# Attention output product: two scaled fp16 parts and six matmuls in one piece, in place of two fp32 matmuls in two pieces

## The chip, the cores and the metric

One NeuronCore of one Trainium2 chip runs the whole kernel. A time is device microseconds (us) of one execution; the profile is one further execution, read with the hardware profiler. Five engines run their own instruction streams and meet at semaphores: TensorE (PE in the rows, PEld for its weight loads), VectorE (DVE), ScalarE (ACT), GpSimd (POOL), and SyncE (SP), which issues the DMAs.

## The reference

Batch 4, sequence 2048, width 256, 16 heads of width 16, all in fp32. With `xn = layernorm(x)`:

```
q, k, v = xn @ w_q.T, xn @ w_k.T, xn @ w_v.T          (split into 16 heads)
attn    = softmax(q @ k.T / 4) @ v                      (per batch and head)
out     = x + concat(attn) @ w_o.T + mxfp4(xn) @ mxfp4(weight).T + bias
```

`mxfp4` rounds blocks of 32 values to a four-bit grid with one power-of-two scale per block. The change concerns `concat(attn) @ w_o.T` alone.

## The kernel before

**Preamble (about 0 to 278 us).** `x` comes in 16 chunks of 512 rows. Each chunk is normalised, turned, projected to q, k and v; q and k go to DRAM as two fp16 parts, the values stay in SBUF as fp32 (`vall`, with a column of ones per head). The scale of a row of `w_v` (a power of two) is taken off there and put onto the rows of the fp32 output weights `wo` (POOL, L500). Pieces of work on the FP4 weights (`weight0` to `weight3`, DVE) are put into chunks 1 to 4. SP stores the four parts of a chunk in order (`store_part`, L364) and then loads a later chunk, so that whatever SP waits for holds the chunk loads behind it.

**Main loop: 64 heads (batch times head), g = 0 to 63.** A head has 16 key tiles t. In each, for four query quarters j, PE makes scores (L911) into one of three PSUM banks that are used in a ring, and ACT takes their exponentials to `probs` (L703). Beside each score matmul PE makes the row scores of a later head (L801) into `ps_m`, and DVE takes their maxima (L1111); 1024 columns are one maximum. After every second quarter PE multiplies `probs` of the tile two before with `vall` (L876, fp32, four queries side by side). So the work goes by half tiles: two scores, two row scores, one set of value products.

The order of all of this is written out by hand. `ring_plan()` lists every use of the three banks in the order of time, each use waiting for the one three before it in the list; and five more pieces stand in each head at fixed turns (t, j), each in PE's stream and each with a copy in ACT's:

- `TILE_TURN` (2, 1): the quantised tile `f_qs` of POOL is turned (L886).
- `QUANT` (4, 1): six bf16 matmuls of 128x128 by 128x256 (L894); ACT copies the result to `f_quant` (L714).
- `SHIFT_TURN` (11, 1): the negated row maxima of the next head are turned (L815); ACT copies, SP stores them.
- `FIRST` (12, 1) and `SECOND` (15, 1), in the 48 heads from g = 16 on: one fp32 matmul each of 128x128 by 128x256, `a_tile[:, k] @ wo[:, k]` for k = 0 and 1 (L901), each into a bank of the ring, and ACT copies them to `f_first` (L720) and `f_second` (L724).

POOL's stream in a head: bias and residual, the add of `f_quant` (L559), the split of the shift (L509 to L513), in heads from 16 on the product `a_tile = a_raw * a_inv` (L565), then `quantise(g + 1)` (L522 to L544), then the adds of the two half products (L577, L581), after which SP stores the 128 rows of the output. Output tile f = g - 16 is made in head g, 16 heads behind; the last batch is done in a tail (`project`, L967), from `a_tail` and the fp32 `wo`. In head 60 SP issues large loads for that tail behind the store of the shift, in head 61 POOL multiplies them (L568, L570, between L565 and `quantise`), and POOL's last product of this kind (L585) stands behind the last L581.

`pe.wait_ge(s_wp, 1)` at chunk `FILL_CHUNK` = 5 makes PE wait for `weight3` before that chunk's projection.

Of the kernel before, what the change touches and what calls it, by code (L numbers as in the profile page):

```python
# [46 lines left out]
V_UNIT = X_UNIT * 2.0 ** V_EXP  # L47
# [13 lines left out]
TILE_TURN, QUANT, SHIFT_TURN, FIRST, SECOND = (2, 1), (4, 1), (11, 1), (12, 1), (15, 1)  # L61


def ring_plan():

    uses = []
    for g in range(NG):
        for t in range(KB):
            for j in range(NJ):
                uses.append((g, "score", t, j))  # L70
                for at, what in ((TILE_TURN, "tile"), (QUANT, "quant")):
                    if (t, j) == at:
# [3 lines left out]
                for at, what in ((FIRST, "first"), (SECOND, "second")):  # L76
                    if (t, j) == at and g >= H:
                        uses.append((g, what, 0, 0))
# [6 lines left out]
def build(nc, x, w_rows, woT, weight, bias, delta_w, delta_act, out):  # L85
# [5 lines left out]
    sums_dram = nc.dram_tensor("sums", [NG, S], F32).ap()  # L91
    inverse_dram = nc.dram_tensor("inverses", [NG, S], F32).ap()

    with ExitStack() as ctx:
# [20 lines left out]
        wo = sb("wo", [P, KK, D])  # L115
        bias_b = sb("bias_b", [P, D])
# [45 lines left out]
        f_second = sb("f_second", [P, D])  # L162
# [8 lines left out]
        a_tile = sb("a_tile", [P, KK, P])  # L171
        o_tile = sb("o_tile", [P, D])
# [52 lines left out]
        s_wos = sem("out_weights_scaled")  # L225
        s_ones = sem("key_ones_ready")
# [53 lines left out]
        s_x0 = sem("first_half_product_ready")  # L280
        s_x0e = sem("first_half_product_copied")
        s_fs = sem("f_sum_ready")
        s_xm = sem("second_half_product_ready")
        s_x1e = sem("second_half_product_copied")
        s_xe = sem("out_tile_ready")
        s_an = sem("attn_tile_normalised")
# [21 lines left out]
        def ring_wait(pe, g, what, t, j):  # L308
# [13 lines left out]
            elif kind == "first":  # L322
                pe.wait_ge(s_x0e, user - H + 1)
            else:
                pe.wait_ge(s_x1e, user - H + 1)
# [6 lines left out]
        def _(sp):  # L332
# [7 lines left out]
            for dst, src in ((w_raw, weight.rearrange("(o p) i -> p o i", p=P)),  # L340
# [4 lines left out]
                sp.dma_start(dst, src).then_inc(s_w, 16)  # L345

# [25 lines left out]
            for n in range(NCH):  # L372
# [4 lines left out]
                for j in range(4):  # L377
                    store_part(n, j)
                    if n >= CPB and (n - CPB) % 2 == 0 and early < SLOTS:
# [4 lines left out]
                        load_part(early, early, j)  # L384
                    if n == NCH - 1 and j == 1:
# [27 lines left out]
            def head(g):  # L413
# [60 lines left out]
        def _(pool):  # L474
# [23 lines left out]
            pool.wait_ge(s_qs, 10)  # L498
# [52 lines left out]
            def head(g):  # L551
# [48 lines left out]
        def _(act):  # L600
# [51 lines left out]
            act.wait_ge(s_qs, 10)  # L652
# [12 lines left out]
            for n in range(NCH):  # L665
# [19 lines left out]
                if n == 0:  # L685
                    factors()
            low(NCH - 1, 3)
# [9 lines left out]
            def head(g):  # L697
                for t in range(KB):
                    for j in range(NJ):
# [533 lines left out]
```

## Time and profile before

| | us |
|---|---|
| median of 3 runs | 2764.41 |
| lowest, highest | 2759.23, 2767.10 |
| the profiled execution | 2764.78 |
| its span on the core, first to last instruction | 2762.9 |

| engine | busy us | share of the span |
|---|---|---|
| PE | 2652.4 | 96% |
| DVE | 2471.1 | 89% |
| ACT | 2432.2 | 88% |
| POOL | 861.8 | 31% |

The busy time of PE counts modelled ends of pipelined matmuls; what PE needs for a piece of work is read from the starts of the instructions. A row of a timeline gives the start, the length, the engine, the line, what it writes and reads, how many were merged, and in brackets how long the engine had been idle and what ended that. The granted TensorE clock is 1.00 of full speed (2.4 GHz) from 892 to 2710 us.

### The profile page before, as it was taken

How to read it: one execution, taken by the hardware profiler on the slowest of the kernel's cores; microseconds unless marked ns; L12 is line 12 of the kernel's file. 1: busy time of each engine (PE TensorE's matmuls, PEld its weight loads, DVE VectorE, ACT ScalarE, POOL GpSimd, SP SyncE). 2: the span in 40 equal slices, each digit the busy share in tenths (PEclk: the TensorE clock that was granted, in tenths of full speed). 3: DMA queues.
4: the chain of work that ended last, by engine and by line, in shares of the span. 5: the costliest groups of instructions: out<-in, count | busy, mean ns of one | idle time of the engine just before them, and what ended most of it. 6: DMA issues, size and time to landing. Idle time of an engine off the chain costs nothing.

```text
span 2762.9 us, 64436 instructions
## 1 busy us (share of the span) xinstructions
PE 2652.4 (96%) x26384; PEld 749.0 (27%) x26384; DVE 2471.1 (89%) x2453; ACT 2432.2 (88%) x4669; POOL 861.8 (31%) x1380
## 2 busy tenths in 40 slices
PE   6778999999999999999999999999999999999988
PEld 3334222222222222222222222222222222222223
DVE  5555999999999999999999999999999999999971
ACT  4444999999999999999999999999999999999986
POOL 2111323333223333233332333323332333323341
PEclk9889999999999999999999999999999999999999
DMA  3332011011111111111111111111111111111201
GB/s 117 115 115 86 23 33 33 24 28 33 31 33 33 35 39 42 44 40 33 38 45 44 39 33 39 45 44 39 32 40 44 44 37 35 41 44 42 71 21 55
DMA packets 126525, 124.91 MB, mean 45 GB/s; under 512 B 42171, under 2 KB 109115, under 8 KB 125751
## 3 DMA queue, kind: packets, MB, share of 16 engines
q1 hardware_dynamic: 126231, 120.80, 15.7%
q8 instruction: 208, 3.41, 0.5%
q14 instruction: 86, 0.70, 0.1%
HBM read 85.59 MB, written 34.46 MB: 43 GB/s over the span
## 4 chain that ended last, share of the span: by engine, by line
PE 88%; ACT 5%; DMA 3%; DVE 2%; issue 1%; POOL 1%; SPq 0%; POOLq 0%; DVEq 0%; ACTq 0%
PE ps_o L876 40%; PE ps_s L911 36%; PE ps_m L801 3%; ACT probs L703 3%; PE ps_s L901 2%; PE ps_s L766 2%; DMA probs<-x 2%; PE ps_s L894 2%; ACT o_raw L693 1%; PE ps_m L784 1%; PE ps_s L886 1%; DVE bn L1047 1%; DMA sums<-o_raw 1%; DVE maxes L1111 0%; DVE a_tail L1072 0%
## 5 line engine op out<-in xcount | busy, mean ns | idle before, releaser
L1111 DVE TENSOR_REDUCE maxes<-ps_m 128x1 f32<-128x1024 f32 x2048 | 2354.0, 1214 | 137.0 <-PE ps_m L801 137.0
L703 ACT ACTIVATE probs<-ps_s 128x512 f32<-128x512 f32 x4096 | 2215.9, 596 | 133.8 <-PE ps_s L911 102.8
L801 PE MATMUL ps_m<-kop,qop 48*128 48x512 f16 x4096 | 1255.9, 383 | 45.2 <-DVE maxes L1111 40.5
L876 PE MATMUL ps_o<-probs,vall 128*17 128x256 f32 x16384 | 1273.1, 385 | 0.0
L911 PE MATMUL ps_s<-qop,kop 50*128 50x512 f16 x4096 | 1248.3, 382 | 19.3 <-ACT probs L703 16.8
L911 PEld LDWEIGHTS ps_s<-qop,kop 50*128 50x128 f16 x4096 | 258.7, 93 | 912.6 <-ACT probs L703 768.8
L876 PEld LDWEIGHTS ps_o<-probs,vall 128*17 128x17 f32 x16384 | 280.3, 95 | 760.6 <-issue 385.5
L801 PEld LDWEIGHTS ps_m<-kop,qop 48*128 48x128 f16 x4096 | 241.5, 94 | 87.0 <-DVE maxes L1111 65.9
L509 POOL TENSOR_SCALAR shift_unit<-negmax 128x16 f32<-128x16 f32 x64 | 13.0, 204 | 673.6 <-DVE negmax L1122 673.6
L559 POOL TENSOR_TENSOR f_sum<-f_sum,f_quant 128x256 f32<-128x256 f32 x48 | 34.7, 723 | 516.4 <-ACT f_quant L714 516.4
L628 ACT ACTIVATE split<-ps_s 128x512 f16<-128x512 f32 x64 | 38.2, 597 | 94.7 <-PE ps_s L766 94.7
L766 PE MATMUL ps_s<-a_tail,w_split 128*128 128x512 f16 x384 | 104.7, 413 | 15.7 <-DVE a_tail L1072 9.4
L491 POOL TENSOR_SCALAR a_tail<-probs,params 128x256 f32<-128x256 f32 x64 | 35.5, 569 | 204.1 <-DVE params L1059 190.3
L559 POOL TENSOR_TENSOR y_tail<-f_sum,f_quant 128x256 f32<-128x256 f32 x16 | 11.6, 724 | 234.0 <-ACT f_quant L714 234.0
L581 POOL TENSOR_TENSOR o_tile<-f_sum,f_second 128x256 f32<-128x256 f32 x48 | 34.9, 727 | 151.2 <-ACT f_second L724 151.1
L1047 DVE BATCH_NORM_STATS2 bn<-probs 128x6 f32<-128x256 f32 x64 | 22.5, 414 | 61.5 <-DMA probs<-x 61.5
L534 POOL TENSOR_SCALAR f_c<-f_c 128x256 f32<-128x256 f32 x64 | 69.4, 1084 | 0.0
L536 POOL TENSOR_SCALAR f_c<-f_c 128x256 f32<-128x256 f32 x64 | 68.4, 1069 | 0.0
L537 POOL TENSOR_SCALAR f_c<-f_c 128x256 f32<-128x256 f32 x64 | 68.4, 1069 | 0.0
L901 PE MATMUL ps_s<-wo,a_tile 128*128 128x256 f32 x192 | 67.1, 431 | 0.0
L766 PEld LDWEIGHTS ps_s<-a_tail,w_split 128*128 128x128 f16 x384 | 36.4, 103 | 67.7 <-issue 23.1
L894 PE MATMUL ps_s<-w_parts,f_qT 128*128 128x256 bf16 x384 | 53.0, 274 | 0.0
(133 smaller groups left out, 1198.9 us busy)
## 6 DMA issues: line engine op xcount, KB each, us to landing
qop<-parts SPq DMA_DIRECT2D x384, 64.0 KB, 2.2
kop<-parts SPq DMA_DIRECT2D x384, 64.0 KB, 2.2
parts<-split SPq DMA_DIRECT2D x64, 256.0 KB, 2.2
probs<-x SPq DMA_DIRECT2D x16, 512.0 KB, 3.9
f_x<-x SPq DMA_DIRECT2D x64, 128.0 KB, 2.2
attn<-o_raw SPq DMA_DIRECT2D x252, 32.0 KB, 1.7
a_raw<-attn SPq DMA_DIRECT2D x48, 128.0 KB
a_inv<-inverses SPq DMA_DIRECT2D x96, 64.0 KB
```

Source lines behind the costliest of these rows:

```text
L534: pool.tensor_scalar(f_c2[:], f_c2[:], HALF_STEP, -HALF_STEP, ALU.add, ALU.add).then_inc(s_fp, 1)
L536: pool.tensor_scalar(f_c4[:], f_c4[:], ONE_STEP, -ONE_STEP, ALU.add, ALU.add).then_inc(s_fp, 1)
L537: pool.tensor_scalar(f_c6[:], f_c6[:], TWO_STEP, -TWO_STEP, ALU.add, ALU.add).then_inc(s_fp, 1)
L703: act.activation(probs[:, (KB * g + t) % PROBS, j], score_bank(g, t, j), ACT.Exp, scale=SCALE).then_inc(s_pr, 1)
L766: mm = pe.matmul(projection_bank(n, j), w_split[:, w, k, j * P:(j + 1) * P], xT[:, n % 2, xp, k], start=(i == 0), stop=(i == len(products) ...
L801: mm = pe.matmul(bank, qop[MAX_ROW:MAX_ROW + KR, s, tile * P:(tile + 1) * P], kop[MAX_ROW:MAX_ROW + KR, s, (2 * p + c) * QC:(2 * p + c + 1 ...
L876: mm = pe.matmul(ps_o[32 * j:32 * j + VE, cols], value_rows(g, t), probs[:, (KB * g + t) % PROBS, j, cols], start=(t == 0 and half == 0), ...
L894: mm = pe.matmul(sum_bank(g, "quant"), f_qT[:, k], w_parts[:, w, k], start=(k == 0 and w == 0), stop=(k == KK - 1 and w == 2))
L901: pe.matmul(sum_bank(g, what), a_tile[:, k], wo[:, k], start=True, stop=True).then_inc(done, 1)
L911: pe.matmul(score_bank(g, t, j), kop[0:KS, u, t * P:(t + 1) * P], qop[0:KS, u, j * QC:(j + 1) * QC], start=True, stop=True).then_inc(s_sc, 1)
L1047: dve.bn_stats(bn[:, t], x_in[:, n % 2, t]).then_inc(s_st, 1)
L1111: dve.tensor_reduce(maxes[:, par, tile, p:p + 1], ps_m[:, bank], AX.XY, ALU.max).then_inc(s_mx, 1)
```

## The change

The tile `a_tile` is split on POOL into a high fp16 part and the fp16 rest; the output weights are scaled by one power of two, taken from their largest value, and split in the same way in the preamble. PE makes high x high, high x low and low x high for both halves k, six fp16 matmuls into one bank, at one turn `OUT` (13, 1); ACT copies the sum once, with the scale back. POOL's two adds become one. In `row_scales` one small DVE step is added (the values keep a further factor of 64, and `wo` loses it), and what waits for it waits for count 11 in place of 10.

```diff
-V_UNIT = X_UNIT * 2.0 ** V_EXP
+A_EXP = 6
+V_UNIT = X_UNIT * 2.0 ** (V_EXP - A_EXP)
...
-TILE_TURN, QUANT, SHIFT_TURN, FIRST, SECOND = (2, 1), (4, 1), (11, 1), (12, 1), (15, 1)
+TILE_TURN, QUANT, SHIFT_TURN, OUT = (2, 1), (4, 1), (11, 1), (13, 1)
...
+            def spread_amax():
+
+                sp.wait_ge(s_oa, 1)
+                sp.dma_start(o_amax_dram.rearrange("(p a) -> p a", a=1), o_amax[:]).then_inc(s_oas, 16)
+                sp.wait_ge(s_oas, 16)
+                sp.dma_start(o_amaxes[:], o_amax_dram.rearrange("(a n) -> a n", a=1).to_broadcast([P, P])
+                             ).then_inc(s_oal, 16)
...
+                    if n == 2 and j == 2:
+                        spread_amax()
...
-                    sp.wait_ge(s_an, f)
+                    if f:
+                        sp.wait_ge(s_an, 3 * f)
...
                     pool.wait_ge(s_al, 3 * 16 * (f + 1))
-                    pool.wait_ge(s_xm, f)
+                    if f:
+                        pool.wait_ge(s_xo, f)
                     pool.tensor_tensor(a_tile[:], a_raw[:], a_inv[:], ALU.mult).then_inc(s_an, 1)
+                    pool.wait_ge(s_an, 3 * f + 1)
+                    pool.tensor_copy(a_split[:, 0], a_tile[:]).then_inc(s_an, 1)
+                    pool.wait_ge(s_an, 3 * f + 2)
+                    pool.tensor_tensor(a_split[:, 1], a_tile[:], a_split[:, 0], ALU.subtract).then_inc(s_an, 1)
...
-                    pool.wait_ge(s_x0e, f + 1)
-                    pool.tensor_tensor(f_sum[:], f_sum[:], f_first[:], ALU.add).then_inc(s_fs, 1)
-                    pool.wait_ge(s_fs, f + 1)
-                    pool.wait_ge(s_tst, 16 * f)
-                    pool.wait_ge(s_x1e, f + 1)
-                    pool.tensor_tensor(o_tile[:], f_sum[:], f_second[:], ALU.add).then_inc(s_xe, 1)
+                    if f:
+                        pool.wait_ge(s_tst, 16 * f)
+                    pool.wait_ge(s_xoe, f + 1)
+                    pool.tensor_tensor(o_tile[:], f_sum[:], f_first[:], ALU.add).then_inc(s_xe, 1)
...
+                if n == FILL_CHUNK - 2:
+                    act.wait_ge(s_oa, 5)
+                    act.activation(wo_split[:, 0].rearrange("p k n -> p (k n)"), wo[:].rearrange("p k n -> p (k n)"),
+                                   ACT.Copy, scale=o_scale[:, 0:1]).then_inc(s_ow, 1)
...
-                        if (t, j) == FIRST and g >= H:
-                            act.wait_ge(s_x0, g - H + 1)
-                            act.wait_ge(s_fs, g - H)
-                            act.activation(f_first[:], sum_bank(g, "first"), ACT.Copy).then_inc(s_x0e, 1)
-                        if (t, j) == SECOND and g >= H:
-                            act.wait_ge(s_xm, g - H + 1)
-                            act.wait_ge(s_xe, g - H)
-                            act.activation(f_second[:], sum_bank(g, "second"), ACT.Copy).then_inc(s_x1e, 1)
+                        if (t, j) == OUT and g >= H:
+                            act.wait_ge(s_xo, g - H + 1)
+                            if g > H:
+                                act.wait_ge(s_xe, g - H)
+                            act.activation(f_first[:], sum_bank(g, "out"), ACT.Copy, scale=o_scale[:, 1:2]
+                                           ).then_inc(s_xoe, 1)
...
-            def half_product(g, what, k, done):
-                ring_wait(pe, g, what, 0, 0)
-                pe.wait_ge(s_an, g - H + 1)
-                pe.matmul(sum_bank(g, what), a_tile[:, k], wo[:, k], start=True, stop=True).then_inc(done, 1)
+            def out_product(g):
+                ring_wait(pe, g, "out", 0, 0)
+                pe.wait_ge(s_an, 3 * (g - H + 1))
+                products = [(k, a, w) for k in range(KK) for a, w in ((0, 0), (0, 1), (1, 0))]
+                for m, (k, a, w) in enumerate(products):
+                    mm = pe.matmul(sum_bank(g, "out"), a_split[:, a, k], wo_split[:, w, k],
+                                   start=(m == 0), stop=(m == len(products) - 1))
+                mm.then_inc(s_xo, 1)
...
+            def out_amax():
+
+                dve.wait_ge(s_wos, KK)
+                dve.tensor_reduce(o_amax[:], wo[:].rearrange("p k n -> p (k n)"), AX.X, ALU.max,
+                                  apply_absolute_value=True).then_inc(s_oa, 1)
+
+            def out_scales():
+
+                dve.wait_ge(s_oal, 16)
+                dve.tensor_reduce(o_top[:], o_amaxes[:], AX.X, ALU.max).then_inc(s_oa, 1)
...
+            def low_out():
+
+                dve.wait_ge(s_ow, 1)
+                dve.scalar_tensor_tensor(wo_split[:, 1].rearrange("p k n -> p (k n)"),
+                                         wo[:].rearrange("p k n -> p (k n)"), o_scale[:, 0:1],
+                                         wo_split[:, 0].rearrange("p k n -> p (k n)"), ALU.mult, ALU.subtract
+                                         ).then_inc(s_owl, 1)
...
                 if 0 < n < FILL_CHUNK:
+                    if n == 1:
+                        out_amax()
+                    if n == FILL_CHUNK - 2:
+                        out_scales()
+                    if n == FILL_CHUNK - 1:
+                        low_out()
                     (weight0, weight1, weight2, weight3)[n - 1]()
```

After its reduction `out_scales` has five small integer steps of DVE on one or two columns, each behind the one before but for one pair. PE waits for `low_out` once, ahead of the main loop.

## Rows read from the trace of the kernel before

**Rows 1.** The profile's page, chain that ended last, share of the span by engine.

```profile
PE 88%; ACT 5%; DMA 3%; DVE 2%; issue 1%; POOL 1%; SPq 0%; POOLq 0%; DVEq 0%; ACTq 0%
```

**Rows 2.** Weight loads of L894, by shape: count | busy us, mean ns | idle before.

```profile
L894 PEld LDWEIGHTS ps_s<-w_parts,f_qT 128*128 128x128 bf16 x384 | 32.3, 98 | 30.1 <-ACT probs L703 27.1
```

**Rows 3.** Instructions on tile f_quant, 280 to 2600 us: durations, first and last start.

```profile
L559 POOL TENSOR_TENSOR f_sum<-f_sum,f_quant x45: 721/723/728, 891.7 to 2586.9; 128x256 f32<-128x256 f32 x45
L559 POOL TENSOR_TENSOR y_tail<-f_sum,f_quant x16: 721/724/728, 291.9 to 854.2; 128x256 f32<-128x256 f32 x16
```

**Rows 4.** Timeline of PE in head 19 (996 to 1035 us), first scores of half tiles.

```profile
1004.25 0.39 PE L911 MATMUL ps_s<-qop,kop 50*128 50x512 f16 x1
...
1005.34 0.39 PE L911 MATMUL ps_s<-qop,kop 50*128 50x512 f16 x1
...
1007.20 0.39 PE L911 MATMUL ps_s<-qop,kop 50*128 50x512 f16 x1
...
1024.32 0.39 PE L911 MATMUL ps_s<-qop,kop 50*128 50x512 f16 x1
...
1026.04 0.39 PE L911 MATMUL ps_s<-qop,kop 50*128 50x512 f16 x1
```

**Rows 5.** Waits of DVE and of ACT, 891 to 2560 us; timeline of DVE, head 19.

```profile
DVE maxes L1111 <- PE ps_m L801: 66.9, 216, 0.5
...
ACT probs L703 <- PE ps_s L911: 70.8, 216, 0.5
...
1009.17 9.07 DVE L1111 TENSOR_REDUCE maxes<-ps_m 128x1 f32<-128x1024 f32 x8
...
1026.71 6.88 DVE L1111 TENSOR_REDUCE maxes<-ps_m 128x1 f32<-128x1024 f32 x6 [0.33 <-PE ps_m L801]
```

**Rows 6.** Timeline of POOL in head 19, and of PE in head 20.

```profile
1019.28 0.72 POOL L565 TENSOR_TENSOR a_tile<-a_raw,a_inv 128x256 f32<-128x256 f32 x1
1020.00 0.55 POOL L522 TENSOR_SCALAR f_xn<-f_x,params 128x256 f32<-128x256 f32 x1
...
1029.02 0.62 POOL L544 TENSOR_TENSOR f_qs<-f_c,params 128x256 bf16<-128x256 f32 x1
...
1039.81 0.28 PE L886 MATMUL ps_s<-identb,f_qs 128*128 128x128 bf16 x2
```

**Rows 7.** Preamble: DVE, ACT, PE; SP's waits, 50 to 110 us; a small store's landing.

```profile
47.32 0.18 DVE L994 TENSOR_SCALAR w_pow<-w_amax 128x16 f32<-128x16 f32 x1
...
53.65 1.40 DVE L1047 BATCH_NORM_STATS2 bn<-probs 128x6 f32<-128x256 f32 x4 [5.39 <-DMA probs<-x]
...
74.45 0.68 DVE L1021 TENSOR_TENSOR y_tail<-y_tail 128x512 f32<-128x512 f32 x1
...
76.24 0.60 ACT L628 ACTIVATE split<-ps_s 128x512 f16<-128x512 f32 x1 [3.91 <-PE ps_s L766]
...
89.23 1.98 PE L766 MATMUL ps_s<-a_tail,w_split 128*128 128x512 f16 x6 [4.19 <-DVE w_parts L1041]
...
SPq L364 <- ACT split L633: 44.6, 14, 7.0
...
inverses<-o_recip SPq DMA_DIRECT2D x63, 8.0 KB, 1.9
```

**Rows 8.** Timelines of SP and POOL in head 61, of PE in head 62.

```profile
2632.62 0.34 SPq L402 DMA_DIRECT2D o_sum<-sums  x1
...
2664.92 0.62 POOL L544 TENSOR_TENSOR f_qs<-f_c,params 128x256 bf16<-128x256 f32 x1
...
2666.47 0.29 PE L886 MATMUL ps_s<-identb,f_qs 128*128 128x128 bf16 x2
```

**Rows 9.** Timeline of the tail, POOL and DVE.

```profile
2736.76 4.54 POOL L585 TENSOR_TENSOR a_tail<-a_tail,vall 48x2048 f32<-48x2048 f32 x1
...
2740.11 0.25 DVE L1198 RECIPROCAL o_inv<-o_turn 128x16 f32<-128x16 f32 x1
...
2741.96 0.62 POOL L595 TENSOR_TENSOR split<-o_turn,o_inv 128x256 f32<-128x256 f32 x1
```

More of the change, by code:

```diff
@@ L75, in ring_plan @@
                     uses.append((g, "shift", 0, 0))
-                for at, what in ((FIRST, "first"), (SECOND, "second")):
-                    if (t, j) == at and g >= H:
-                        uses.append((g, what, 0, 0))
+                if (t, j) == OUT and g >= H:
+                    uses.append((g, "out", 0, 0))
     return {use: (n % BANKS, uses[n - BANKS] if n >= BANKS else None) for n, use in enumerate(uses)}
@@ L115, in build @@
         wo = sb("wo", [P, KK, D])
+        wo_split = sb("wo_split", [P, 2, KK, D], F16)
+        o_amax = sb("o_amax", [P, 1])
+        o_amaxes = sb("o_amaxes", [P, P])
+        o_top = sb("o_top", [P, 1])
+        o_bits = sb("o_bits", [P, 3], I32)
+        o_scale = sb("o_scale", [P, 2])
         bias_b = sb("bias_b", [P, D])
@@ L171, in build @@
         a_tile = sb("a_tile", [P, KK, P])
+        a_split = sb("a_split", [P, 2, KK, P], F16)
         o_tile = sb("o_tile", [P, D])
@@ L225, in build @@
         s_wos = sem("out_weights_scaled")
+        s_oa = sem("out_weight_amax_step")
+        s_oas = sem("out_weight_amax_stored")
+        s_oal = sem("out_weight_amax_loaded")
+        s_owb = sem("out_scale_bits_ready")
+        s_ow = sem("out_weight_high_part_ready")
+        s_owl = sem("out_weight_low_part_ready")
         s_ones = sem("key_ones_ready")
@@ L321, in ring_wait @@
                 pe.wait_ge(s_she, user + 2)
-            elif kind == "first":
-                pe.wait_ge(s_x0e, user - H + 1)
             else:
-                pe.wait_ge(s_x1e, user - H + 1)
+                pe.wait_ge(s_xoe, user - H + 1)
         def tail_banks():
@@ L651, in _ @@
                 high_x(0, k)
-            act.wait_ge(s_qs, 10)
+            act.wait_ge(s_qs, 11)
             act.wait_ge(s_wn, 16)
@@ L716, in head @@
                             copy_shift(g + 1)
-                        if (t, j) == FIRST and g >= H:
-                            act.wait_ge(s_x0, g - H + 1)
-                            act.wait_ge(s_fs, g - H)
-                            act.activation(f_first[:], sum_bank(g, "first"), ACT.Copy).then_inc(s_x0e, 1)
-                        if (t, j) == SECOND and g >= H:
-                            act.wait_ge(s_xm, g - H + 1)
-                            act.wait_ge(s_xe, g - H)
-                            act.activation(f_second[:], sum_bank(g, "second"), ACT.Copy).then_inc(s_x1e, 1)
+                        if (t, j) == OUT and g >= H:
+                            act.wait_ge(s_xo, g - H + 1)
[3 more added lines that the diff above has]
+                                           ).then_inc(s_xoe, 1)
             for g in range(NG):
@@ L932, in head @@
                         transpose_shift(g + 1)
-                    if (t, 1) == FIRST and g >= H:
-                        half_product(g, "first", 0, s_x0)
-                    if (t, 1) == SECOND and g >= H:
-                        half_product(g, "second", 1, s_xm)
+                    if (t, 1) == OUT and g >= H:
+                        out_product(g)
                     if t == 2 and g:
@@ L1089, in row_scales @@
                 dve.wait_ge(s_qs, 7)
+                dve.tensor_scalar(r_bits[:, 4:6], r_bits[:, 4:6], -1.0, 254.0 + V_EXP, ALU.mult, ALU.add).then_inc(s_qs, 1)
                 dve.tensor_scalar(r_bits[:, 0:2], r_half[:], 127.0 + W_EXP, None, ALU.add).then_inc(s_qs, 1)
                 dve.tensor_scalar(r_bits[:, 2:4], r_half[:], -1.0, 127.0 + W_EXP, ALU.mult, ALU.add).then_inc(s_qs, 1)
-                dve.wait_ge(s_qs, 9)
+                dve.wait_ge(s_qs, 10)
                 dve.tensor_scalar(row_scale[:].bitcast(I32), r_bits[:], 23, None, ALU.logical_shift_left).then_inc(s_qs, 1)
-                dve.wait_ge(s_qs, 10)
+                dve.wait_ge(s_qs, 11)
                 dve.tensor_tensor(w_row[:, 0:4], w_row[:, 0:4], row_scale[:, 0:4].unsqueeze(2).to_broadcast([P, 4, D]),
@@ L1106, in low_weights @@
                                   w_split[:, 0, :, 2 * D:WD], ALU.subtract).then_inc(s_wlo, 1)
+            def out_amax():
[5 more added lines that the diff above has]
+                dve.tensor_reduce(o_top[:], o_amaxes[:], AX.X, ALU.max).then_inc(s_oa, 1)
+                dve.wait_ge(s_oa, 2)
+                dve.tensor_scalar(o_bits[:, 2:3], o_top[:].bitcast(I32), 23, None, ALU.logical_shift_right
+                                  ).then_inc(s_oa, 1)
+                dve.wait_ge(s_oa, 3)
+                dve.tensor_scalar(o_bits[:, 2:3], o_bits[:, 2:3], 254.0, V_EXP + 1.0, ALU.min, ALU.max).then_inc(s_oa, 1)
+                dve.wait_ge(s_oa, 4)
+                dve.tensor_scalar(o_bits[:, 0:1], o_bits[:, 2:3], -1.0, 254.0 + V_EXP, ALU.mult, ALU.add
+                                  ).then_inc(s_owb, 1)
+                dve.tensor_scalar(o_bits[:, 1:2], o_bits[:, 2:3], -float(V_EXP), None, ALU.add).then_inc(s_owb, 1)
+                dve.wait_ge(s_owb, 2)
+                dve.tensor_scalar(o_scale[:].bitcast(I32), o_bits[:, 0:2], 23, None, ALU.logical_shift_left
+                                  ).then_inc(s_oa, 1)
+                dve.wait_ge(s_oa, 5)
+            def low_out():
[4 more added lines that the diff above has]
+                                         ).then_inc(s_owl, 1)
             def take_max(unit, par, tile, p, bank):
```

21 lines of the change are left out of this document (9 added, 12 removed).

## Prediction

> **What bounds the kernel now.** First the chain of work that ended last: 88% of it is PE, 5% ACT, 2% DVE [rows 1]. So a microsecond taken out of PE's stream counts, as long as no other engine holds PE back there. The reader is to see an engine that sets the pace, not one that is merely busy.
>
> Second, the pace of whole heads, from the add of `f_quant`, which comes once a head. In the 16 heads without output products the first and the last stand at 291.9 and 854.2 us: 562.3 / 15 = 37.49 us a head. In the 45 heads with them it is (2586.9 - 891.7) / 44 = 38.53 us [rows 3]. The two fp32 products therefore cost 1.04 us a head, and that is all the main loop could give if they became free: 48 x 1.04 = 50 us.
>
> Third, where that microsecond lies. PE's timeline repeats half tile by half tile: 1004.25 to 1005.34 is a plain one, 1.09 us. The half tile with the six bf16 matmuls of `QUANT` is 1005.34 to 1007.20, 1.86 us; that with `FIRST` is 1024.32 to 1026.04, 1.72 us [rows 4]; `SECOND` repeats it. So `QUANT` pushes PE back by 0.77 us and each fp32 product by 0.63, the pair by 1.26.
>
> Fourth, why 1.26 us of PE cost only 1.04. DVE needs 9.07 / 8 = 1.134 us for the maximum of a half tile, more than PE's 1.09; after a long undisturbed stretch DVE holds PE back by 0.04 us a half tile, and an insertion in PE's stream lets DVE catch up. Insertions leave it idle: 66.9 us in 216 waits, 0.33 us of it behind `FIRST` [rows 5]. So 0.22 us of the pair is work that PE would have waited for anyway. ACT waits for PE as well, 70.8 us [rows 5]; it isn't the bound.
>
> **The change, part by part.**
>
> *PE in the heads.* Out go two insertions of 0.63 us, in comes one of six 16-bit matmuls of the shape of `QUANT` (128x128 by 128x256, one bank, one copy behind it). The nearest row is `QUANT` itself, 0.77 us, as the operand sizes are the same; fp16 in place of bf16 is the one difference. Bounds: not under the 0.63 of one fp32 product, not over 0.77 plus one weight load left bare, 0.098 us [rows 2], 0.87. The gain is 1.26 - 0.77 = 0.49 us a head, between 0.39 and 0.63. It is whole only if DVE doesn't take it back. Behind `QUANT` PE keeps its short half tiles for seven in a row, though DVE has its reciprocal there as well; from `OUT` to the end-of-head wait at t = 1 of the next head there are seven. So DVE doesn't hold PE back behind `OUT` either, and the 0.22 us is regained once, as now: 37.49 + 0.77 - 0.22 = 38.04 us a head, the same 0.49 from the other side. 48 x 0.49 = **-23.5 us** (-18.7 to -30.2).
>
> Six matmuls bring six full weight loads, 98 ns each [rows 2]; the six of `QUANT` cost 0.77 us all told [rows 4], so their loads lie beside the matmuls. A rule speaks against this: the Trainium skill ("TensorE: Matmul & The Clock Gate", Part 3, The mechanism) says that a weight load overlaps matmuls in flight only when it goes to another row group, and here all go to the same. By the row the sum keeps its 0.49 us a head, by the rule it would lose 0.10 (the second rival); the trace disagrees with the rule as far as `QUANT` goes.
>
> *ACT.* One copy fewer a head, the other with a scale taken from a column. It waits for PE behind such an insertion now [rows 5], so it is worth nothing; if ACT were late, the next scores would wait for its bank.
>
> *POOL in the heads.* A cast and a subtraction come in behind `a_tile`, one add goes. By the nearest rows one input costs 0.55 us and two cost 0.72 [rows 6]; with the gap between dependent steps I take 1.4 us. `a_tile` ends at 1020.00 in head 19. `OUT` would be due at 1026.04 + 1.09 - 0.63, and two scores later, about 1027.0: 7.0 us of cover, and PE's new wait costs nothing. Behind it `quantise` moves 1.4 us back: `f_qs` is done at 1029.64 and turned at 1039.81 [rows 6], 10 us of cover. The output tile needs one copy, at t = 13 in place of 15, so it is earlier and SP's store with it. Where the cover is gone is head 62: the tail's products delay `quantise` in head 61, `f_qs` ends at 2665.54, and PE turns it at 2666.47 [rows 8]. With 1.4 us more and PE 0.5 us earlier it comes 0.95 us late: **+0.95** (0 to +1.5).
>
> *Head 61.* The read of the sums goes out only at 2632.62 [rows 8], as the store before it stands behind the large loads which SP issued in head 60 at t = 11, ahead of `OUT`. That moment doesn't move with the end of head 60, so one head's gain is lost: **+0.5** (0 to +0.6).
>
> *Preamble.* `spread_amax` makes SP issue two small DMAs and wait for one to land, about 1.9 us, with the last store of chunk 2 and the load of chunk 5 queued behind it. SP waits there for ACT anyway, 44.6 us in 14 waits [rows 7], so it is hidden unless the landing takes twice as long. `out_amax` lies in DVE's 5.39 us of waiting for chunk 3 [rows 7]. `out_scales` starts where `weight2` does, 74.45; one short reduction and five steps of 0.18 us or a little more end by 75.6 to 76.2. ACT then makes a copy of 0.60 us, with the copy of 76.24 queued behind it: 0 to 0.6 us late, I take 0.2. `low_out` is bare: it stands ahead of `weight3`, and PE waits for that at 89.23 after 4.19 us of idleness [rows 7]; a two-input pass of this size is 0.68, so +0.7. One more small step in `row_scales`, with the first weights waiting for it: +0.1. Together **+1.0** (0 to +3).
>
> *Tail.* POOL's last product starts at 2736.76, behind the second half's add, and the quotient at 2741.96, though its other input, the reciprocal, is done at 2740.36 [rows 9]. With `OUT` two tiles before the end the product is done some 5 us sooner and the reciprocal is what ends the wait: 2741.96 - 2740.4 = 1.56, **-1.5** (-1.6 to 0).
>
> **Sum:** -23.5 + 0.95 + 0.5 + 1.0 - 1.5 = -22.6 us. The profiled execution took 2764.78 us (1.9 of it outside the span), 0.4 above the median of the runs, so the forecast is 2764.8 - 22.6 = **2742.2 us**. About 0.3%, 8.3 us, is what a measurement of this kernel can tell from no change.
>
> **The rivals.**
>
> *DVE takes part of it back.* If DVE holds PE throughout, nothing of the 0.77 us is regained and a head is 37.49 + 0.77 = 38.26, a gain of 0.27: 48 x 0.27 = 13.0, less 0.95 for the rest: 2764.8 - 13.0 + 0.95 = 2752.8 us. For it: DVE is the slower one per half tile. Against it: it is idle behind every insertion [rows 5].
>
> *The weight loads lie bare.* Then the piece is 0.77 + 6 x 0.098 = 1.36 us, 0.10 more than the pair: 48 x 0.10 + 0.95 = 5.7, 2770.5 us, no change that can be told. For it only that the piece follows a half tile of other row groups; against it the 0.77 of `QUANT`. The rule of the skill's TensorE page named above is this rival's.
>
> *POOL is late (slower).* PE's wait at `OUT` for the split of the tile takes the place of the fp32 matmuls; every engine stands behind it. It costs nothing until cast and subtraction take 7.0 us, eats the gain at 7.5, and from there each further microsecond costs 48. At the price of POOL's longest instruction [rows 9], 4.54 us each, it is 9.1 - 7.0 = 2.1 us late: 2764.8 - 22.6 + 101 = 2843 us. For it: 16-bit outputs and a dependent pair. Against it: `f_qs` has a 16-bit output too and takes 0.62 [rows 6].
>
> **How the numbers follow.** Forecast 0.85; DVE 0.06; bare loads 0.04; POOL late 0.02; 0.03 for what I don't see, in the preamble above all. The forecast's own ends are -30.2 and -18.7 for the main loop with the small terms around them: 2764.8 - 30.2 + 0.5 = 2735, and 2764.8 - 18.7 + 3.6 = 2750. Beyond the upper end lie the three rivals, 0.12, so the range is 2735 to 2750. Faster by over 0.3%: 0.85 + 0.06 + 0.01 = 0.92. Within: 0.04 + 0.01 = 0.05. Slower: 0.02 + 0.01 = 0.03.
>
> **What would show it.** Right: heads 17 to 60 at 38.03 to 38.05 us; the half tile of `OUT` 1.86 us long, and plain ones of 1.09 on to the next head; DVE's idle time down to about 1.1 us a head; `a_split` done some 5 us before `OUT`; PE waiting for `f_qs` in head 62 alone; the quotient of the tail behind the reciprocal. Wrong: a half tile of `OUT` near 2.4 us (bare loads), half tiles of 1.13 behind it (DVE), or PE idle with POOL as the releaser in most heads.

## The result, and the profile of the changed kernel

The changed kernel takes **2753.37 us** (median of 5 runs, 2752.18 to 2754.61), the kernel before took 2765.16 beside it (5 runs, 2759.23 to 2767.58). The ratio is 0.9959, with a 95% interval of 0.9944 to 0.9973: faster by 0.41%, more than the 0.3% that can be told from no change, and about half of the 22.6 us forecast. The time lies 3.4 us above the upper end of the range. The profiled execution took 2752.18 us, with a span of 2749.6; the span before was 2762.9, so it lost 13.3 us. That is the sum to be explained below.

The rival "DVE takes part of it back" gave 2752.8 us, which is nearly the time measured. That is a coincidence: its mechanism has to be looked for in the rows, and it isn't there. Start with the stage that carried the forecast.

**The heads did what was forecast.** The page's chain that ended last has the same shape as before [rows 1], PE at 88%:

```profile
PE 88%; ACT 4%; DMA 3%; DVE 2%; issue 1%; SPq 0%; POOL 0%; POOLq 0%; DVEq 0%; ACTq 0%
```

The instructions on tile `f_quant`, once a head (durations, first and last start), answer to [rows 3]:

```profile
L578 POOL TENSOR_TENSOR f_sum<-f_sum,f_quant x44: 721/723/728, 898.7 to 2533.9; 128x256 f32<-128x256 f32 x44
L578 POOL TENSOR_TENSOR y_tail<-f_sum,f_quant x16: 722/724/728, 298.9 to 861.2; 128x256 f32<-128x256 f32 x16
```

Without output products a head takes (861.2 - 298.9) / 15 = 37.49 us, as before. With them it takes (2533.9 - 898.7) / 43 = 38.03 in place of 38.53. PE's timeline in head 19, which answers to [rows 4], shows the new half tile:

```profile
1030.91 0.39 PE L939 MATMUL ps_s<-qop,kop 50*128 50x512 f16 x1
1032.00 0.39 PE L939 MATMUL ps_s<-qop,kop 50*128 50x512 f16 x1
1032.54 0.83 PE L927 MATMUL ps_s<-wo_split,a_split 128*128 128x256 f16 x6
1033.86 0.39 PE L939 MATMUL ps_s<-qop,kop 50*128 50x512 f16 x1
```

A plain half tile is 1032.00 - 1030.91 = 1.09 us, that with `OUT` 1033.86 - 1032.00 = 1.86, as `QUANT`'s. DVE still waits for PE, less often. Its waits from 926 to 2560 us (total us, count, mean), for [rows 5]:

```profile
DVE maxes L1170 <- PE ps_m L825: 47.2, 129, 0.5
```

and its timeline in head 19, each group of maxima with the idle time ahead of it:

```profile
1013.36 1.23 DVE L1170 TENSOR_REDUCE maxes<-ps_m 128x1 f32<-128x1024 f32 x1 [0.52 <-PE ps_m L825]
...
1034.53 11.54 DVE L1170 TENSOR_REDUCE maxes<-ps_m 128x1 f32<-128x1024 f32 x10 [0.39 <-PE ps_m L825]
1046.26 4.62 DVE L1170 TENSOR_REDUCE maxes<-ps_m 128x1 f32<-128x1024 f32 x4 [0.18 <-PE ps_m L825]
```

0.52 + 0.39 + 0.18 = 1.09 us of idleness a head remain (1.1 forecast), 47.2 us over the 43 heads. Had DVE held PE back behind `OUT`, the 0.39 wouldn't be there, and PE's next seven half tiles, from 1033.86 to 1041.52, would be longer than the 1.09 us that each takes. The tile comes in time, as POOL's timeline shows [rows 6]:

```profile
1024.78 0.72 POOL L585 TENSOR_TENSOR a_tile<-a_raw,a_inv 128x256 f32<-128x256 f32 x1
1025.57 0.40 POOL L587 CAST a_split<-a_tile 128x256 f16<-128x256 f32 x1
1026.04 0.67 POOL L589 TENSOR_TENSOR a_split<-a_tile,a_split 128x256 f16<-128x256 f32 x1
```

The second part is done at 1026.71 and `OUT` starts at 1032.54, 5.8 us later.

**Where the rest went.** A head starts with its first exponential on ACT. Such starts cut the span into stretches that can be set against the terms of the sum (us; the forecast's 0.49 of a head is counted in the stretch where the head lies):

| stretch | before | after | difference | forecast |
|---|---|---|---|---|
| preamble, to head 0 | 278.6 | 285.5 | +6.9 | +1.0 |
| heads 0 to 15 | 601.9 | 602.0 | +0.1 | 0 |
| heads 16 to 60 | 1733.9 | 1711.4 | -22.5 | -22.05 |
| head 61 | 46.98 | 47.64 | +0.66 | 0 |
| head 62 | 38.11 | 40.02 | +1.91 | +0.46 |
| head 63 and tail | 63.38 | 62.97 | -0.41 | -2.0 |
| sum | 2762.9 | 2749.6 | -13.3 | -22.6 |

So the main term was right to half a microsecond, and against the forecast 9.6 us were lost at the ends: 5.9 in the preamble, 3.0 in heads 62 and 63 with the tail, 0.7 in head 61. Both columns come from one profiled execution each. The preamble's length moves by some microseconds from one execution to the next (in experiments 6 and 7, which leave it as it is here, head 0 begins at 288.66 and 290.32), so its row is the least certain.

**The preamble.** SP's timeline around `spread_amax` (start, us, idle time in brackets where there is any):

```profile
58.06 0.36 SPq L380 DMA_DIRECT2D parts<-split  x1
58.46 0.47 SPq L358 DMA_DIRECT2D out_weight_amax<-o_amax  x1
66.17 0.33 SPq L360 DMA_DIRECT2D o_amaxes<-out_weight_amax  x1
66.54 0.43 SPq L380 DMA_DIRECT2D parts<-split  x1
67.02 0.47 SPq L342 DMA_DIRECT2D probs<-x  x1
```

SP's wait for that store, from 50 to 110 us, and the two small DMAs among those issued from 50 to 72 us (count, KB, us to landing):

```profile
SPq L360 <- DMA out_weight_amax<-o_amax: 7.2, 1, 7.2
```

```profile
o_amaxes<-out_weight_amax SPq DMA_DIRECT2D x1, 64.0 KB, 4.9
out_weight_amax<-o_amax SPq DMA_DIRECT2D x1, 0.5 KB, 7.7
```

The forecast had 1.9 us here, from the store of the inverses [rows 7]. The load of chunk 5 (`probs`) stands behind the wait. It goes out at 67.02 us, against 63.71 before, and what needs it is late on every engine in turn, first DVE, then ACT, then PE:

```profile
73.18 1.41 DVE L1073 BATCH_NORM_STATS2 bn<-probs 128x6 f32<-128x256 f32 x4 [10.22 <-DMA probs<-x]
...
92.08 0.74 DVE L1162 SCALAR_TENSOR_TENSOR wo_split<-wo,o_scale,wo_split 128x512 f16<-128x512 f32 x1
```

```profile
95.39 2.74 PE L790 MATMUL ps_s<-a_tail,w_split 128*128 128x512 f16 x6 [4.14 <-DVE w_parts L1067]
```

The statistics of chunk 5 began at 67.69 us before, so they are 5.49 late, 5.26 more than those of chunk 4, which were 0.23 late. Of that, 3.3 us are the later issue of the load. The rest is the load's own time: 6.2 us from its issue to the statistics in place of 4.0, with the 64 KB read of the maxima issued just ahead of it; whether that read slows it wasn't tested by itself. `low_out` (the second DVE row) adds 0.74 ahead of `weight3`, and the projection behind it takes 2.74 us in place of 1.98 [rows 7], now all of it at half clock (0.50 from 94 to 98 us).

**Head 62.** POOL's step and PE's turn, which answer to [rows 8]:

```profile
2651.80 0.62 POOL L563 TENSOR_TENSOR f_qs<-f_c,params 128x256 bf16<-128x256 f32 x1
```

```profile
2652.57 0.27 PE L910 MATMUL ps_s<-identb,f_qs 128*128 128x128 bf16 x2 [1.02 <-ACT probs L729]
```

PE waits 1.02 us (0.95 forecast). The releaser named is ACT, but that copy had long been done; the row that ends just ahead of PE's start is POOL's, at 2652.42. Then comes what wasn't forecast. Busy time in stretches of the span (start:end and length; PE, PEld, DVE, ACT, POOL in us; then the granted clock, DMA share, GB/s):

```profile
2650.00:2652.00 2.00, 1.34 (x8) 0.28 (x4) 1.95 (x3) 1.99 (x5) 1.84 (x4) 1.00 0.00 0
2654.00:2656.00 2.00, 2.00 (x14) 0.28 (x12) 1.23 (x1) 1.14 (x3) 0.00 (x0) 0.50 0.51 150
...
2732.40:2736.00 3.60, 3.55 (x10) 2.89 (x11) 0.59 (x1) 0.00 (x0) 0.00 (x0) 0.57 0.00 0
```

The clock is at full speed while PE waits and at half, 1.2 GHz, from 2653.6 to 2657.0. Head 62 had no such half-clock stretch before.

**Tail.** The last row of that fence is a second such stretch, in the last projections. POOL's and PE's timelines there, for [rows 9]:

```profile
2727.10 0.62 POOL L617 TENSOR_TENSOR split<-o_turn,o_inv 128x256 f32<-128x256 f32 x1 [3.05 <-DVE o_inv L1263]
```

```profile
2732.45 6.95 PE L993 MATMUL ps_m<-wo,a_tail 128*128 128x256 f32 x24 [4.46 <-DMA a_tail<-split]
```

The quotient now stands behind the reciprocal, as forecast. Counted from the start of head 63 it comes at 40.49 us in place of 42.44, and PE's last projections at 45.84 in place of 47.81. But the 24 records of them take 6.95 us; before they took 5.45.

### The profile page after: what moved, and what is told of

Read it like the earlier page. It is cut to its first block, busy times and chain, and to the rows that moved or that the text cites. A ratio compares the mean times of both kernels' runs of the same rounds, so it can differ in the third digit from the quotient of the medians.

```text
span 2749.6 us, 64542 instructions
## 1 busy us (share of the span) xinstructions
PE 2638.3 (96%) x26480; PEld 746.4 (27%) x26480; DVE 2468.9 (90%) x2462; ACT 2424.3 (88%) x4622; POOL 877.5 (32%) x1428
## 4 chain that ended last, share of the span: by engine, by line
PE 88%; ACT 4%; DMA 3%; DVE 2%; issue 1%; SPq 0%; POOL 0%; POOLq 0%; DVEq 0%; ACTq 0%
PE ps_o L900 41%; PE ps_s L939 36%; PE ps_m L825 3%; ACT probs L729 2%; PE ps_s L790 2%; DMA probs<-x 2%; PE ps_s L918 2%; ACT o_raw L719 1%; PE ps_s L927 1%; PE ps_m L808 1%; PE ps_s L910 1%; DVE bn L1073 1%; DMA sums<-o_raw 1%; DVE maxes L1170 0%; PE ps_m L993 0%
## 5 line engine op out<-in xcount | busy, mean ns | idle before, releaser
L1073 DVE BATCH_NORM_STATS2 bn<-probs 128x6 f32<-128x256 f32 x64 | 22.5, 414 | 65.2 <-DMA probs<-x 65.2
L808 PE MATMUL ps_m<-w_split,a_tail 128*128 128x256 f16 x384 | 51.8, 289 | 0.0
L719 ACT ACTIVATE o_raw<-ps_o 128x512 f32<-128x512 f32 x64 | 38.2, 597 | 11.6 <-PE ps_o L900 11.4
```

Of the source, the lines that this page charges most:

```text
L719: act.activation(o_raw[:], ps_o[:], ACT.Copy).then_inc(s_or, 1)
L808: mm = pe.matmul(value_bank()[:, t * D:(t + 1) * D], xT[:, n % 2, xp, k, tile], w_split[:, w, k, 2 * D:WD], start=(m == 0), stop=(m == len ...
```

## The experiments

All kernels are edits of the changed kernel. The kernel before was run beside them: 2767.88 us (median of 10 runs) beside the first four, 2767.16 (7 runs) beside the others. Where a kernel was executed only once, stretches of its trace are compared and not its whole time, since the start of head 0 moves by some microseconds from run to run: half-clock stretches lie in other places of the preamble.

**1. The broadcast without SP.** The changed kernel's largest miss is put down to SP's wait. So the wait is taken away, and with it the small store and the 64 KB read: PE spreads the 128 maxima over the partitions, and DVE reduces them from PSUM.

```
-                    if n == 2 and j == 2:
-                        spread_amax()
...
                 project_values(n, 0)
+                if n == 2:
+                    pe.wait_ge(s_oa, 1)
+                    pe.matmul(ps_m[:, 0, 1, 0:P], o_amax[:].to_broadcast([P, P]), identf[:], ...)
...
-                dve.tensor_reduce(o_top[:], o_amaxes[:], AX.X, ALU.max)
+                dve.tensor_reduce(o_top[:], ps_m[:, 0, 1, 0:P], AX.X, ALU.max)
```

> SP's wait is the preamble's loss: in the changed kernel SP issues the small store at 58.46 us and stands until 66.15, and the load of chunk 5 goes out at 67.02 in place of 63.71. Here the maxima are spread by one matmul into a free bank and SP waits for nothing. Theory SP's wait: statistics of chunk 5 start at about 67.9 us in place of 73.18, head 0 begins at about 280.2 in place of 285.5, heads 17 to 60 stay at 38.03, the time falls by 5.3 us to about 2748. Rival (the loss lies with the added work of DVE and ACT, SP's wait only shows it): chunk 5 stays within 1 us of 73.2 and the time within 1 us of 2753.4.

Measured: 2745.56 us (4 runs, 2744.21 to 2747.56), ratio to the kernel before 0.9922 (0.9905 to 0.9938); span of the profiled run 2743.8, 5.8 under the changed kernel's. The load of chunk 5 and its statistics, on SP and on DVE:

```profile
62.34 1.78 SPq L342 DMA_DIRECT2D probs<-x  x1
```

```profile
68.31 1.41 DVE L1075 BATCH_NORM_STATS2 bn<-probs 128x6 f32<-128x256 f32 x4 [5.70 <-DMA probs<-x]
```

4.87 us earlier than with the wait (73.18), and head 0 starts at 279.78, 5.7 earlier. Heads (38.03), head 61 (47.65), head 62 (40.05) and the tail (62.94) stay as they were. So the broadcast by way of SP, its wait and its two DMAs, is what the preamble lost, all but a microsecond of it in these two traces. That it costs microseconds doesn't hang on one trace: every time of this kernel lies 4.6 us or more under every time of the changed kernel.

**2 and 3. Why the store took 7.7 us.** Three causes were open: the 4-byte pieces, their standing next to each other in memory, and the 256 KB store issued 0.4 us ahead of it. Both kernels start from the first experiment and give SP the store and its wait back, while nothing reads what it stores. In one, the pieces are the same and each lies on 512 bytes of its own:

```
-        o_amax_dram = nc.dram_tensor("out_weight_amax", [P], F32).ap()
+        o_amax_dram = nc.dram_tensor("out_weight_amax", [P, P], F32).ap()
...
+                sp.dma_start(o_amax_dram[:, 0:1], o_amax[:], ...).then_inc(s_oas, 16)
+                sp.wait_ge(s_oas, 16)
```

> As the run with the matmul, but SP also makes the small store at its place and waits for it, with each of the 128 four-byte pieces on its own 512 bytes of DRAM; nothing reads it. Theory neighbours (pieces that fall on neighbouring addresses are completed one by one): lands in about 2 us, as other small stores do (1.9), chunk 5 not late. Rival company (it has to wait for the 256 KB store that SP issued 0.4 us ahead, which landed at 65.90 too): about 7 us, chunk 5 about 5 us late. Rival size (four-byte pieces are slow wherever they go): about 7 us as well.

In the other, they lie side by side as in the changed kernel, but SP first waits until the last part of chunk 2 is ready. The store ahead was issued 5.5 us earlier and has landed by then:

```
+                sp.wait_ge(s_c2, 4 * 2 + 3 + 1)
+                sp.dma_start(o_amax_dram.rearrange("(p a) -> p a", a=1), o_amax[:]).then_inc(s_oas, 16)
+                sp.wait_ge(s_oas, 16)
```

> As the run with the matmul, but SP also makes the small store in its first form (128 neighbouring four-byte pieces) and waits for it, only after the last part of chunk 2 is ready, some 4 us after the store before it, so that nothing of this kernel is in flight with it; nothing reads it. Theory neighbours: lands in 6 to 8 us all the same and makes chunk 5 later by that. Rival company: about 2 us. Rival size: 6 to 8 us; it is told from neighbours by the padded store.

The small store among the DMAs issued, first spread out, then alone:

```profile
out_weight_amax<-o_amax SPq DMA_DIRECT2D x1, 0.5 KB, 1.9
```

```profile
out_weight_amax<-o_amax SPq DMA_DIRECT2D x1, 0.5 KB, 7.9
```

Spread out it lands in 1.9 us beside the other store; side by side it takes 7.9 with no other DMA of this kernel in flight. So for pieces of 4 bytes it is their standing side by side, and neither their size alone nor the company. Nor is standing side by side enough: the store of the inverses [rows 7] writes 128 neighbouring pieces of 64 bytes (8.0 KB), and its 63 landings take 1.4 to 3.2 us in the changed kernel. The time isn't spent in sending the pieces: in the slow stores and in the fast one all packets of 4 bytes have started by 1.43 us after the issue, and take 7 to 9 ns each. The Trainium skill ("DMA: Bandwidth & Descriptors", Specifications) says that a transfer under 512 B makes the DMA engine read, modify and write. By a rule on size alone the two stores would be alike, and 1.9 against 7.9 us disagrees with that. A conflict of such steps between pieces on one stretch of 512 bytes could explain both, but no run here shows it. For the kernel, statistics of chunk 5 started at 68.73 us with the spread store, 0.42 behind experiment 1, as SP waits 4.1 us for ACT there anyway, and at 76.87 with the late one. Each was executed once: 2749.06 (span 2747.3, head 0 at 283.32, with time lost later in the preamble) and 2758.09 (span 2756.3, head 0 at 292.25).

**4. How much is the merging, how much fp16?** One piece of two fp32 matmuls into one bank, without the split and its preamble work:

```
-                products = [(k, a, w) for k in range(KK) for a, w in ((0, 0), (0, 1), (1, 0))]
-                for m, (k, a, w) in enumerate(products):
-                    mm = pe.matmul(sum_bank(g, "out"), a_split[:, a, k], wo_split[:, w, k], ...)
+                for k in range(KK):
+                    mm = pe.matmul(sum_bank(g, "out"), a_tile[:, k], wo[:, k], start=(k == 0), stop=(k == KK - 1))
```

> The change's one piece at its place, but of the two fp32 matmuls of before: no split, no scales, no second part of the output weights, preamble as before. It tells the share of the six fp16 matmuls from the share of having one piece in place of two. In the trace of before four fp32 records of 256 columns follow each other at 0.216 us (12 of them in 2.59 us), so two products are 0.86 us, and a single one cost 0.63 with its entry and exit, 0.20 over its 0.43. Theory both: the half tile is pushed back by about 0.86 + 0.20 = 1.06 us, heads of 38.33 us, 0.20 of the gain of 0.50 a head from the merger and 0.30 from fp16. Rival merger alone: heads of 38.03. Rival fp16 alone: heads of 38.53. Head 0 begins at 278.6 to 279 us; time by the first theory 2765 - 9.4 - 1.5 = about 2754.

Measured: 2760.37 us (7 runs, 2755.26 to 2761.48), ratio 0.9967 (0.9956 to 0.9978). The rows on `f_quant`, and PE's half tile:

```profile
L576 POOL TENSOR_TENSOR f_sum<-f_sum,f_quant x44: 721/724/728, 893.0 to 2541.2; 128x256 f32<-128x256 f32 x44
```

```profile
1027.20 0.39 PE L926 MATMUL ps_s<-qop,kop 50*128 50x512 f16 x1
...
1027.73 1.13 PE L915 MATMUL ps_s<-wo,a_tile 128*128 128x256 f32 x4
...
1029.35 0.39 PE L926 MATMUL ps_s<-qop,kop 50*128 50x512 f16 x1
```

The half tile is 2.15 us, so the two fp32 products in one piece push PE back by 2.15 - 1.09 = 1.06 in place of 1.26, and a head takes (2541.2 - 893.0) / 43 = 38.33. Of the 0.50 us a head, the merging gives 0.20 and fp16 0.30. The ratios to the kernel before, 0.9967 here and 0.9959 for the changed kernel, have overlapping intervals, so as the change stood, most of what fp16 gave went back at the ends. The profiled runs show where, though this one, at 2755.66 us, is 4.7 under its median: fp16 gives 45 x 0.30 = 13.5 us, and against this kernel (head 0 at 279.58, head 61 45.37, head 62 37.91) the changed one loses 5.9 in the preamble and 2.3 + 2.1 in heads 61 and 62. That leaves 3.2; the spans, 2753.6 and 2749.6, differ by 4.0. (The 2.3 of head 61 also moves from run to run, as is told below.)

**5. The weight split moved behind the gap.** From the first experiment on: ACT's copy goes to the end of chunk 5 and `low_out` to the end of chunk 6, off the path from the statistics of chunk 5 to its projection.

```
-                if n == FILL_CHUNK - 2:
+                if n == FILL_CHUNK:
                     act.wait_ge(s_oa, 5)
...
-                    if n == FILL_CHUNK - 1:
-                        low_out()
                     (weight0, weight1, weight2, weight3)[n - 1]()
+                if n == FILL_CHUNK + 1:
+                    low_out()
```

> The run with the matmul in place of SP's wait, and the two passes that make the fp16 parts of the output weights moved on: ACT's from the end of chunk 3 to the end of chunk 5, DVE's from ahead of weight3 to the end of chunk 6. In the changed kernel DVE's pass (0.74 us) stands ahead of weight3, PE starts chunk 5's first projection 0.66 us later than that chunk's statistics account for, and takes 2.74 us for it at half clock where before it took 1.98. Theory bare passes: between the statistics of chunk 5 and the first projection copied of chunk 5 lie 23.5 us as before (67.69 to 91.24), not 25.0 (73.18 to 98.17), and head 0 begins 0.7 to 1.5 us sooner than in the run with the matmul (279.8). Rival: the passes are hidden and only the clock differs from run to run; then the stretch is 25 us and head 0 within 0.5 us of 279.8.

From the statistics of chunk 5 to ACT's first copy behind its projection: 95.22 - 71.55 = 23.67 us, against 23.55 in the kernel before, 24.53 in experiment 1 and 24.99 in the changed kernel. Not all of the 0.9 us gained on experiment 1 is the two passes. The projection itself starts 21.66 us behind the statistics here and 21.74 in experiment 8, which has the same edit; it starts 22.31 behind them in experiment 1 and 22.21 in the changed kernel. So the passes cost about 0.6 us. What is left, from the projection's start to ACT's copy, follows the clock: in experiment 8 the projection ran at half clock, and the whole stretch is 24.36 us in spite of the edit. The whole didn't become shorter: 2748.15 us (one execution), head 0 at 282.64, as the statistics of chunk 3 were already late in this run (42.97 against 40.3). For the total it is inconclusive.

**6. POOL's order in head 61.** The changed kernel, with the step that makes `f_qs` ahead of the two tail products:

```
+                if g < NG - 1:
+                    quantise(g + 1)
                 if last and u == 1:
                     pool.wait_ge(s_te, 4 * 16)
                     ...
-                if g < NG - 1:
-                    quantise(g + 1)
```

> The changed kernel, but in head 61 POOL quantises the tile of head 62 ahead of the two products for the tail, so that the cast and the subtraction no longer push the quantised tile past its turn. Theory POOL late in head 62 (forecast at 0.95 us, now with the clock that fell to half there for 3.4 us behind the wait): head 62 falls from 40.02 us to 38.11 - 0.50 = 37.6, and the granted clock keeps its full level in it; the time falls by 2.4 us. Rival: the slow clock there comes from the stop in head 61 and not from the wait in head 62; then it falls by the wait alone, 0.9, to 39.1.

PE's turn no longer waits:

```profile
2654.50 0.29 PE L910 MATMUL ps_s<-identb,f_qs 128*128 128x128 bf16 x2
```

Head 62 takes 37.61 us in place of 40.02, with the clock at full speed in all of it. So 2.41 us went with this wait, though it was only 1.02 long. The half-clock stretch behind it doesn't always come, though. In experiment 7, which leaves POOL's order as it was, PE waits as long as in the changed kernel, and the clock stays at full speed through head 62 (the wait, and the head as one stretch):

```profile
2655.04 0.27 PE L910 MATMUL ps_s<-identb,f_qs 128*128 128x128 bf16 x2 [1.03 <-ACT probs L729]
```

```profile
2649.10:2687.60 38.50, 37.22 (x371) 9.43 (x369) 21.41 (x21) 36.16 (x70) 20.51 (x31) 1.00 0.09 23
```

That head takes 38.53 us. So the wait alone costs 38.53 - 37.61 = 0.92 us, and the half-clock stretch the other 1.49. In the traces with this wait the stretch came in five (40.02 to 40.08 us: the changed kernel and experiments 1, 2, 3 and 5) and not in the sixth; in the four without the wait (the kernel before and experiments 4, 6 and 8) it never came. What decides it once the wait is there wasn't tested. The expected total missed: 2753.22 (one execution; head 0 began at 288.66, and the tail was 64.39, with half-clock in it for 6.8 us).

**7. Work for PE ahead of the last projections.** 18 matmuls of 512 columns, which nothing reads, fill the gap of 4.46 us:

```
             for c in range(6):
                 project(2 * c, 0)
+            for _ in range(18):
+                pe.matmul(ps_s[:, 2], identh[:], wo_split[:, 0].rearrange("p k n -> p (k n)"), start=True, stop=True)
             pe.wait_ge(s_tl, 16 * NJ)
```

> The changed kernel with 18 matmuls of 512 columns into an unused bank, about 3.9 us, behind the first six projections of the tail, where PE otherwise stands still for 4.46 us ahead of the last head's rows. Theory clock: the 24 records behind that take 5.45 us, as before, and not 6.95, and from the start of head 63 to the end lie 61.5 us in place of 62.97: the 1.5 us that were forecast for the tail come out. Rival: the projections are slow for another reason (operands, banks), then they stay at about 6.9 us. A part of the computation is added that nothing reads.

```profile
2728.79 4.05 PE L999 MATMUL ps_s<-wo_split,identh 128*128 128x512 f16 x18
2733.42 5.45 PE L993 MATMUL ps_m<-wo,a_tail 128*128 128x256 f32 x24 [0.59 <-DMA a_tail<-split]
```

The same 24 records take 5.45 us again, with the granted clock at 1.00 in them (without the filling 0.57 over the first 3.6 us), and head 63 with the tail 61.49 in place of 62.97. So it was the clock, and PE's idleness was what took it. The Trainium skill ("TensorE: Matmul & The Clock Gate", Part 1, What's actually happening) says that "the default state is throttled, and activity releases the throttle"; the trace agrees, 5.45 us with the filling and 6.95 without. The total was 2750.85 (one execution, head 0 at 290.32).

**8. Experiments 1, 5, 6 and 7 together.**

> All four together: the matmul in place of SP's wait, the late passes for the output weights, POOL's order in head 61, PE kept at work in the tail. If each is a cost of its own they add up: -5.5 - 0.9 - 2.4 - 1.5 = -10.3 us against the changed kernel, a span of about 2739.3, a time of about 2742, the forecast of 2742.2, and 0.83% under the kernel before. Rival: they hide behind each other (the clock above all), then less than 8 us comes out.

Measured: **2740.56 us** (4 runs, 2738.23 to 2743.5), ratio to the kernel before 0.9905 (0.9889 to 0.9922), faster by 0.95%. It beats both kernels. The heads are as in the changed kernel:

```profile
L576 POOL TENSOR_TENSOR f_sum<-f_sum,f_quant x44: 721/723/728, 892.2 to 2527.5; 128x256 f32<-128x256 f32 x44
```

(2527.5 - 892.2) / 43 = 38.03. Its profiled run has a span of 2736.7, 12.9 under the changed kernel's: head 0 at 279.0 (-6.5), head 61 45.06 (-2.6), head 62 37.61 (-2.4), head 63 and tail 61.5 (-1.5), together -13.0. The sum expected was -10.3. Head 0, head 62 and the tail give -10.4 of it; the 2.6 of head 61 come on top, and none of the four edits aims at them: without any edit that bears on it, head 61 took 45.19 us in experiment 7 and 46.98 to 47.65 in experiments 1, 2, 3, 5 and 6. The heads themselves were left alone.

## Why the prediction was half right

**The heads, -23.5: right.** The half tile of `OUT` is 1.86 us, so the piece costs 0.77, which is `QUANT`'s price. A head has 0.50 less (0.49 forecast). The working had named both sides of it, PE's 1.26 and DVE's 0.22, and experiment 4 agrees with that reading: an insertion of 1.06 us gives 38.33 = 37.49 + 1.06 - 0.22. What the working didn't see is why the pair was dear: a piece pays 0.20 for coming in at all (1.26 - 1.06), and the pair paid it twice.

**The rivals.** DVE's (38.26 a head) is refuted by 38.03. Bare weight loads would have made the half tile 1.09 + 1.36 = 2.45; it is 1.86. The Trainium skill ("TensorE: Matmul & The Clock Gate", Part 3, The mechanism) has the rule that stood for them, that a weight load overlaps matmuls in flight only when it goes to another row group. The trace disagrees as far as these six go. POOL was late nowhere in the main loop: 0.40 and 0.67 us of work, 5.8 us of cover.

**The preamble, +1.0: the step that failed.** It read "hidden unless the landing takes twice as long", and the landing took four times as long, 7.7 us in place of 1.9. The nearest row had pieces of another size: the store of the inverses writes 128 neighbouring pieces of 64 bytes, this one 128 neighbouring pieces of 4. SP's waits for ACT were the cover that the working took them for, but a short one: a landing of 1.9 us is hidden (experiment 2), while of 7.7 us, from 58.46 on, only the time up to about 63.3 is, where the kernel before issues the last store of chunk 2; the load of chunk 5 stands behind it. The broadcast's read, behind the wait, was given no price either. The range allowed +3; it was +6.9, of which experiment 1 gives back 5.7, and the weight split accounts for 0.6 on the stretch where it stands (experiment 5; 0.7 forecast). Two slips of the working changed nothing: the wait of 5.39 us is DVE's wait for chunk 4, not 3, and the small terms' own bounds add up to -1.6 and +5.1, where the range was built with +0.5 and +3.6. With +5.1 it would have ended at 2751.2, still below the 2753.37.

**Head 62, +0.95: the wait right, the clock behind it left out.** PE waited 1.02 us as forecast, which costs 0.92 by itself; the stretch at 1.2 GHz behind it added 1.49 (experiment 6). The forecast priced a wait at its length, which was right only where that stretch didn't come.

**The tail, -1.5: the mechanism right, then taken back.** The last projections start 1.97 us sooner, counted from head 63. Before, the first six projections waited for POOL [rows 9] and PE's idleness came in two parts, 2.74 and 1.44 us, with the half-clock stretch between them (granted clock 0.55 and 0.60 from 2742 to 2746 us), where work was waiting anyway. Now they run at once, PE is idle 4.46 us in one piece, and the half clock falls on the last projections, 1.50 us (experiment 7).

**Head 61, +0.5 less a head's gain: 0.7 too low.** PE's stop in it grew from 6.48 to 7.03 us. That is the +0.5 in this pair of traces, but not a proof of it: with the same code around it the stop is 5.35 to 7.08 us in the experiments. The other 0.6 lies behind the stop, where the clock is at half for 10.2 us in the changed kernel and for 6.8 before (2633.0 to 2639.8 us, which the mean of 1.00 from 892 to 2710 us hides). In all traces the head takes 2.5 to 3.0 us over its pace and its stop where that stretch is 10.2 us long, and 1.7 to 2.0 where it is 6.8 (the kernel before, experiments 4, 7 and 8). What sets the stop and the stretch wasn't tested.

The list of what would show it right or wrong served: every line of it about heads 17 to 60 came out as forecast, and none of them looked at the preamble, to which the text had given "what I don't see".

## What to carry to other kernels

A gain per head could be read here from the nearest shape of instruction to the hundredth, and it still arrived only as far as the setup that pays for it stayed off the path: look for the queue that must wait, and for what stands behind it with a due time. A store is priced by a row with pieces of the same size and the same layout. A wait of TensorE can cost more than its length, by the clock that may follow it, and an end of work that comes sooner can leave TensorE idle longer in one piece.

## What the runs showed of the hardware that was not expected

- 128 neighbouring pieces of 4 bytes, one from each partition, took 7.7 and 7.9 us to land, and the same pieces on 512 bytes each 1.9; 128 neighbouring pieces of 64 bytes take 1.9 too (median of 63). The 256 KB store issued 0.4 us ahead of the first was also late, landing 7.8 us after its issue; ahead of the spread store it took 2.1.
- A wait of 1.02 us in head 62 was followed by a stretch at half clock (2653.6 to 2657.0 us), which cost 1.5 us more than the wait alone; with the wait gone there was none, but in experiment 7 none came behind the same wait either. One of 4.46 us in the tail was followed by such a stretch too, at a cost of 1.5 us; with the gap filled it was gone (experiments 7 and 8).
- Two fp32 matmuls in one bank push the scores back by 1.06 us, the same two in different half tiles by 0.63 each, so a piece pays 0.20 for coming in at all, and each product 0.43.
